# Query and key parts in memory by pair, dimension and head, with terms side by side

## The edit

The memory of the query parts becomes [pair, dimension, head, copy, part, token] and that of the key parts [pair, dimension, head, part, token]. A partition's share of a store is then one row of 6 KB (queries) or 3 KB (keys) where it was six or three rows of 1 KB. A load that held three, two or one terms is split into loads of one term each, 8 partitions wide: 36 loads for a pair in place of 18, of the same bytes (3 MB in all). Three are issued behind each store in place of two, and four in each slot in place of two.

```diff
-        RUNS = ((0, 3), (3, 5), (5, 6))
-        LOADS = 6 * len(RUNS)
+        LOADS = 6 * TERMS
...
-        qs = nc.dram_tensor("query_parts", [2, 3, HD, H, TOK], BF16).ap()
-        ks = nc.dram_tensor("key_parts", [3, HD, H, TOK], BF16).ap()
+        qs = nc.dram_tensor("query_parts", [NP, HD, H, 2, 3, PT], BF16).ap()
+        ks = nc.dram_tensor("key_parts", [NP, HD, H, 3, PT], BF16).ap()
...
-            for a, b in RUNS:
+            for t in range(TERMS):
                 for c in range(2):
-                    lanes = slice((TERMS * c + a) * HD, (TERMS * c + b) * HD)
-                    q = qs[c, 0:b - a, :, :, bass.ds(pr * PT, PT)].rearrange("w d h n -> (w d) h n")
-                    plain = qs[0, 0:b - a, :, c:H:2, bass.ds(pr * PT, PT)].rearrange("w d h n -> (w d) h n")
-                    k = ks[3 - (b - a):3, :, c:H:2, bass.ds(pr * PT, PT)].rearrange("w d h n -> (w d) h n")
-                    yield q_st[lanes, r, :, :], q
-                    yield q_two[lanes, r, :, c, :], plain
-                    yield k_two[lanes, r, :, :], k
+                    lanes = slice((TERMS * c + t) * HD, (TERMS * c + t + 1) * HD)
+                    yield q_st[lanes, r, :, :], qs[pr, :, :, c, Q_PART[t]]
+                    yield q_two[lanes, r, :, c, :], qs[pr, :, c:H:2, 0, Q_PART[t]]
+                    yield k_two[lanes, r, :, :], ks[pr, :, c:H:2, 2 - K_PART[t]]
...
-                        dst = qs[:, :, :, :, PT * (i // 2):PT * (i // 2) + PT].rearrange("c w d h n -> (d h) (c w) n")
+                        dst = qs[i // 2].rearrange("d h c w n -> (d h) (c w) n")
...
-                        dst = ks[:, :, :, PT * (i // 2):PT * (i // 2) + PT].rearrange("w d h n -> (d h) w n")
+                        dst = ks[i // 2].rearrange("d h w n -> (d h) w n")
...
-                    for _ in range(2):
+                    for _ in range(3):
                         if i >= 4 and loads:
                             sp.dma_start(*loads.pop(0)).then_inc(s_first, 16)
...
-                                for _ in range(2):
+                                for _ in range(4):
                                     sp.dma_start(*loads.pop(0)).then_inc(s_load[1 - r], 16)
```

## The computation

```python
x = x + 0.5 * ffn(layernorm(x))      # 8 experts, each takes its top 512 tokens
x = x + attn(layernorm(x))
x = x + 0.5 * ffn(layernorm(x))
# attn:
Q, K, V = proj(Wq), proj(Wk), proj(Wv)                 # [b, h, s, 8]
scores = (Q @ K.T + einsum('bhqd,qkd->bhqk', Q, pek[idx])) / sqrt(8)
attn = softmax(where(causal, scores, -inf))
out = attn @ V + einsum('bhqk,qkd->bhqd', attn, pev[idx])
return out.transpose(...) @ Wo.T
```

## Baseline

| what | us |
|---|---|
| median of 3 runs | 812.59 |
| profiled execution | 816.94 |
| its span | 815.2 |
| TensorE matmul busy | 618.5 (76%) |
| VectorE busy | 476.7 (58%) |
| ScalarE busy | 268.3 (33%) |
| 8 query stores, 768 KB each, issue to landing (median) | 5.3 |
| 8 key stores, 384 KB each, issue to landing (median) | 6.2 |

### Its profile

The page is one execution under the profiler, slowest core; times in us unless marked ns, Lnnn a source line. Parts: engine busy times, 40 slices in busy tenths (PEclk is TensorE's granted clock), DMA queues, the critical chain, the costliest instruction groups (busy, mean ns, idle before and its releaser), DMA issues.

```text
span 815.2 us, 24611 instructions
## 1 busy us (share of the span) xinstructions
PE 618.5 (76%) x10720; PEld 467.8 (57%) x10720; DVE 476.7 (58%) x1556; ACT 268.3 (33%) x390; POOL 263.8 (32%) x300
## 2 busy tenths in 40 slices
PE   6456887653745798999998989899896644888871
PEld 2233555431324687888887878788785333365531
DVE  6786222236922567686867776677768988332210
ACT  3561122251632332434332323333240464012220
POOL 2336788851633000000000000006121007588873
PEclk9655799975975889999999999999999855599987
DMA  8435233325597928384746554467254423423331
GB/s 207 145 88 142 48 44 44 39 27 155 180 233 219 123 44 124 53 125 64 121 68 104 84 102 78 82 99 132 48 129 103 132 76 110 138 48 42 42 36 14
DMA packets 104606, 79.32 MB, mean 97 GB/s; under 512 B 25753, under 2 KB 97586, under 8 KB 104370
## 3 DMA queue, kind: packets, MB, share of 16 engines
q1 hardware_dynamic: 91042, 62.78, 37.3%
q0 software_dynamic: 13440, 14.95, 11.0%
q10 hardware_dynamic: 16, 0.00, 0.0%
HBM read 50.64 MB, written 27.01 MB: 95 GB/s over the span
## 4 chain that ended last, share of the span: by engine, by line
PE 55%; DVE 20%; POOL 10%; issue 7%; DMA 5%; ACT 2%; SPq 1%; DVEq 0%; POOLq 0%; ACTq 0%
PE banks L1103 12%; PE banks L1170 7%; PE banks L1018 6%; PE banks L1160 6%; PE banks L1129 6%; PE banks L1106 6%; DVE arena L1337 5%; PE banks L1030 4%; POOL out_dram L604 3%; POOL x_mid L604 3%; DMA key_parts<-arena 3%; POOL arena L592 2%; DVE arena L1486 2%; PE banks L1121 2%; DVE arena L1213 1%
## 5 line engine op out<-in xcount | busy, mean ns | idle before, releaser
L837 ACT ACTIVATE arena<-banks 128x1024 f32<-128x1024 f32 x96 | 101.5, 1058 | 198.0 <-PE banks L1129 198.0
L1486 DVE TRANSPOSE_TENSOR_REDUCE arena<-banks 128x32 f32<-128x1024 f32 x96 | 120.0, 1250 | 44.7 <-PE banks L1106 37.9
L1103 PE MATMUL banks<-arena 128*128 128x32 bf16 x3072 | 127.8, 194 | 15.0 <-issue 7.1
L1103 PEld LDWEIGHTS banks<-arena 128*128 128x128 bf16 x3072 | 106.9, 101 | 37.8 <-issue 34.1
L770 ACT ACTIVATE arena<-banks,arena 128x512 f32<-128x512 f32 x64 | 44.0, 687 | 165.9 <-PE banks L1018 165.9
L652 POOL COPY arena<-arena 128x576 f32<-128x576 f32 x8 | 5.3, 668 | 287.6 <-PE banks L1160 284.8
L1018 PE MATMUL banks<-arena 128*128 128x512 f32 x128 | 73.7, 720 | 18.7 <-DVE arena L1418 18.7
L1106 PE MATMUL banks<-arena 96*128 96x64 bf16 x1536 | 80.6, 196 | 2.8 <-issue 2.8
L1403 DVE TENSOR_TENSOR arena<-banks,arena 128x256 f32<-128x256 f32 x32 | 13.6, 425 | 107.1 <-PE banks L1030 107.1
L592 POOL DMA_INDIRECT arena<-table,arena x64 | 62.2, 972 | 30.8 <-issue 18.6
L1030 PEld LDWEIGHTS banks<-arena 128*128 128x128 f32 x512 | 58.4, 192 | 19.6 <-ACT arena L770 19.5
(11 more groups left out here) (200 smaller groups left out, 913.5 us busy)
## 6 DMA issues: line engine op xcount, KB each, us to landing
query_parts<-arena SPq DMA_DIRECT2D x8, 768.0 KB, 5.3
arena<-query_parts SPq DMA_DIRECT2D x16, 384.0 KB
table<-arena SPq DMA_DIRECT2D x2, 2176.0 KB, 10.5
arena<-in_L_ffn_fc2s_dram SPq DMA_DIRECT2D x4, 1024.0 KB, 10.0
arena<-query_parts SPq DMA_DIRECT2D x16, 256.0 KB
arena<-query_parts SPq DMA_DIRECT2D x32, 128.0 KB
key_parts<-arena SPq DMA_DIRECT2D x8, 384.0 KB, 6.2
arena<-query_parts SPq DMA_DIRECT2D x16, 192.0 KB
```

The lines of the kernel that those rows point to most:

```text
L837: nc.scalar.activation(dst, psum[:, 2 * r:2 * r + 2, :].rearrange("p u (h n) -> p u h n", h=H), ACT.Exp, scale=HD ** -0.5).then_inc(s_prob, 1)
L1103: pe.matmul(sc[:, :, 2 * a:2 * a + 2], rel_k[:, y:y + P], q_st[:, r, :, q0 + 2 * a:q0 + 2 * a + 2], start=(a == 0), stop=False, skip_group ...
L1486: step(v.tensor_reduce(mp, psum[:, 2 * (s % 3):2 * (s % 3) + 2, :].rearrange("p u (h n) -> p (u h) n", n=32), AX.X, ALU.max, apply_transpo ...
```

## A guess before measuring

Transfers were taken to bound the stage from 208 to 262 us, TensorE and the maxima the eight pairs. Terms +4 -2 +3.5 -2 = +3.5 us, about 1 us for issue and 1 us for pairs gave 817 us (804 to 831).

## On the chip

| | before | after |
|---|---|---|
| median of 4 runs, us | 812.41 (809.63 to 814.14) | 936.0 (929.84 to 940.97) |
| ratio, 95% interval | | 1.15 (1.1455 to 1.1546) |
| span of the profiled execution, us | 815.2 | 935.2 |
| first score matmul of the pairs starts at, us | 257.6 | 268.7 |
| last one starts at, us | 602.1 | 722.8 |

The kernel became 124 us slower. In the profiled executions the first score matmul starts 11 us later and the pairs take 110 us longer (454.1 in place of 344.5); what follows them is as long as before.

A forecast was written before the change was run, and what follows sets the result against it.

The forecast's parts named there:

- both of 1 us: Two small costs added to the +3.5 us sum: about 1 us for issue, 1 us for loads missing a pair's start.
- The rate of the 8-partition loads: First pair's loads: 122 GB/s at full share gives 26 us, 102 gives 31, against 24 before; 2 to 7 us more.
- The pairs: Eight pairs: transfers fill about 30 of 41 us and barely fit; loads missing a pair's start counted at 1 us.
- The count of issues: SyncE queue in a pair: 36 loads of 0.65 to 0.8 us, 2.6 to 3.2 us in a 3.4 us slot.
- The order of the first loads: Before the first pair: last three loads go behind the last key store, so first scores come about 3.5 us later.
- The waits for key stores: Stage from 208 to 262 us: spreading the loads shortens the 10 us waits and gives back about 2 us.
- Stores of larger rows: Stores of queries and keys: 6 and 3 KB rows move the same bytes, 2 us off their 21 us.
- The rival, strides in memory make the loads slow: Loads reach store rate in compact layout; stage 8 us shorter, kernel 805 us; chance of over 0.5% faster 0.25.

## Afterwards

### Why the prediction was wrong

The main cause: each load of the changed kernel writes only 8 neighbouring partitions, and such a load moves 51 to 53 GB/s. In the pairs all transfers together moved 60 to 67 GB/s, so the 3.1 MB of a pair need about 50 us beside 40 us of work, and loads that were hidden set the pace: the seven pairs that run beside loads took 59 us each, the last one, which has none, 40.4. With the same 36 loads, bytes, order and memory layout, but the 8 rows of a load spread over 48 partitions with a step of 6 ("spread lanes" below), the kernel took 791.69 us in place of 936.0. With the split alone in the old layout it took 947.32.

The prediction said 817 us (804 to 831), slower. The direction was right, on a chance of 0.52, and the size was wrong by 119 us. (Its terms, with both of 1 us counted, add up to 5.5 us, 818 and not 817; the miss is not there.) Point by point:

- **The rate of the 8-partition loads was mis-sized, and this step failed.** The prediction took a stretch with 71 GB/s at a DMA share of 0.58 and divided, to get 122 GB/s at full share; so it charged 26 to 31 us a pair, where the runs showed some 50. But a share of 0.5 to 0.6 was all that such loads can fill. In the changed kernel's pairs it stands at 0.49 to 0.61, at 60 to 67 GB/s. The trace of before held the answer, in the views below. Dividing a rate by a busy share is right only if nothing but the number of engines limits it.
- **What stands behind the low rate.** The Trainium skill (SBUF — State Buffer, "Door 1: The DMA port swizzle") says that DMA bandwidth depends on how many of the buffer's 16 ports the partitions reach, that four neighbouring partitions share a port, and that one port is good for some 27 GB/s. By that rule 8 neighbours have 2 ports, 16 have 4 and 24 have 6, by estimate from the page's figure 54, 108 and 162 GB/s. The traces agree for 8 partitions (51 to 53 GB/s) and about for 16 (103 to 119, other transfers included); for 24 they have 142 to 146, 10 to 12% less. They do not agree with the engines as the limit. The Trainium skill (DMA: Bandwidth & Descriptors, "Why a DMA increments its semaphore by 16 and not by 1") has a load of 8 outer rows use 8 of 16 engines, wherever the rows lie. The share near 0.5 fits that, but laying the same 8 rows on partitions with a step of 6 left their number as it was and lifted the limit.
- **The pairs: "Both fit, barely; should loads miss a pair's start, each of seven pairs pays. I count 1 us."** The danger was named and priced wrongly. TensorE waited for loads six times within the pairs, 49.1 us. The follow-up costs, which the prediction did not have, were as large: gaps in TensorE without a semaphore behind them grew from 16.2 us to 61.5, and its matmuls took 19 us more, as the mean granted clock of the pairs fell from 0.95 to 0.82. With the lanes spread the gaps shrank to 1.5 us, so they too come with the narrow loads. How is open: single 16 KB packets of the instruction queue lie inside or near some of the gaps (in the one from 288.9 to 293.5 us, one of about 2 us), which suggests instructions fetched late behind the loads, but no run isolates it.
- **The count of issues.** The prediction had 36 issues of 0.65 to 0.8 us fit in a pair. That held: the kernel with spread lanes issues the same 36 at 0.65 us each and took 791.69 us. The kernel before with each load halved by heads, 36 loads of the old widths, took 803.44 us beside 816.19, but an issue cost it only 0.376 us. What the prediction did not have is that the queue sat up to 15.1 us on single issues of the slow loads.
- **The order of the first loads, 3.5 us later for the first scores.** In part. The first scores came 11 us later. With halved loads of the old widths, three behind each store as well, they came 4 us later, as forecast; with the spread lanes in the very same order not later at all (257.1 against 257.6 us). So the order by itself costs nothing here once the loads are fast enough, and most of the 11 us is their rate again: the last load landed 7.70 us after its issue, with spread lanes 4.25.
- **The waits for key stores, 2 us back from spreading the loads in time.** They gave back 0.6 us: 11.64 and 8.29 us in place of 10.35 and 10.19. With the lanes spread over partitions they took 4.48 and 5.17 us. So it was the rate of the loads that held these stores up, more than their order.
- **Stores of larger rows, 2 us.** About that or nothing: 791.69 us in the new layout, 793.36 in the old, with spread lanes, on two chips.
- **The rival, strides in memory make the loads slow.** It was refuted. The compact layout with narrow loads moved 60 GB/s; the old layout with spread lanes took 793.36 us.

Two views of the kernel before, for the first two points (share in tenths, then GB/s). From 262 to 292 us, 0.75 us to a column, it loads onto 24, then 16, then 8 partitions:

```profile
DMA  0038888888888889999999999997865745555344
GB/s 0 22 102 227 142 143 141 142 142 146 164 142 142 142 141 179 178 105 92 115 102 108 113 98 141 124 83 71 93 55 71 104 41 60 51 51 75 46 90 66
```

The 24 stand at 142 GB/s for 8 us with a share of 8 tenths; the prediction's division took them to 171, a rate that they do not show by themselves. The finest view, 281 to 292 us, has the 8-partition loads in its later part (0.275 us to a column):

```profile
DMA  9998778888756546586543564565555542265336
GB/s 89 86 101 78 67 67 78 97 97 82 60 52 52 52 78 115 75 119 60 45 34 30 82 67 37 56 60 48 48 56 86 86 63 34 26 123 101 37 45 108
```

The rate comes back to 52, 52, 52 and 48, 48 GB/s while the share stands at 5 or 6 tenths: a rate of its own, not a load with room above it. Where the rate is lower (26 to 45) the share mostly is too.

### What to carry to other kernels

Look at how many partitions a transfer writes, and which, before splitting it: bytes, packets and outer rows may all stay the same while the rate falls to a half or a third. Where a sum runs over partitions, their order is free, and a small load can be laid over them with a step; here that turned a loss of 15% into a gain of 3%. And a rate below a full DMA share is not to be scaled up to a full one: look in the finest view for the floor to which the rate returns.

### What the runs showed of the hardware

- With loads of 1 KB pieces to 8 neighbouring partitions the rate kept coming back to 51 to 53 GB/s; with the 8 lanes on every second of 16 partitions it did not fall below 68 in the 9 us looked at; in the stretch of the kernel before with 24 neighbours it was 142 to 146.
- The same 84,450 packets of 62.78 MB held the DMA engines for 350 us or 218 us, by the partitions that they write.
- Beside the slow loads TensorE stood for up to 9 us at a time (61.5 us in all) with no semaphore to wait for, and the SyncE queue for up to 15.1 us on one issue; with spread lanes 1.5 us of gaps were left, and the longest issue took 3.5 us.
- Slow loads also slowed stores issued among them: two key stores that landed after 11.64 and 8.29 us took 4.48 and 5.17 us once the same loads went to spread partitions.
